# The four sums of left operands in each feed-forward block: GpSimd in place of VectorE

**Trace summary.** How to read it: one execution, slowest core, us unless ns; L and a number is a source line. 1 busy time by engine, 2 the same in 40 slices (tenths; PEclk the granted TensorE clock), 3 DMA queues, 4 the chain that set the end, 5 groups by cost and what they waited for, 6 DMA issues and landing times. The chain is left out here.

```text
span 1538.5 us, 18965 instructions
## 1 busy us (share of the span) xinstructions
PE 1510.3 (98%) x7072; PEld 1194.7 (78%) x7072; DVE 1037.7 (67%) x1555; ACT 594.8 (39%) x933; POOL 319.8 (21%) x336
## 2 busy tenths in 40 slices
PE   9999999999999999999999999998999999999998
PEld 9955766666578888888888888886788788878887
DVE  5545455545578767887778877789755866677664
ACT  5633233323334433343434434335433643363221
POOL 1332222222222232023221142201420024200000
PEclk9999999999999999999999999999999999999999
DMA  9677767666643445225443154314544545474442
GB/s 364 244 240 232 244 192 240 209 208 212 217 178 116 158 164 178 71 101 174 166 160 107 65 186 158 121 51 190 171 130 137 204 129 190 149 286 165 165 167 107
DMA packets 102378, 267.19 MB, mean 174 GB/s; under 512 B 11792, under 2 KB 30352, under 8 KB 98448
## 3 DMA queue, kind: packets, MB, share of 16 engines
q1 hardware_dynamic: 57072, 169.50, 32.7%
q0 software_dynamic: 23424, 79.71, 14.6%
q10 hardware_dynamic: 21792, 16.78, 3.3%
HBM read 169.44 MB, written 96.50 MB: 173 GB/s over the span
## 5 line engine op out<-in xcount | busy, mean ns | idle before, releaser
L896 PE MATMUL ps_o<-v_hi,pt_hi 128*128 128x512 f32 x512 | 205.6, 402 | 1.2 <-DVE v_stage L1486 1.2
L896 PE MATMUL ps_s<-m_hi,x_hi 128*128 128x512 f32 x512 | 200.6, 392 | 0.4 <-DVE m_lo L1461 0.4
L898 PE MATMUL ps_o<-v_hi,pt_lo 128*128 128x512 f32 x512 | 200.1, 391 | 0.0
L898 PE MATMUL ps_s<-m_hi,x_lo 128*128 128x512 f32 x512 | 199.5, 390 | 0.0
L897 PE MATMUL ps_o<-v_lo,pt_hi 128*128 128x512 f32 x512 | 199.5, 390 | 0.0
L897 PE MATMUL ps_s<-m_lo,x_hi 128*128 128x512 f32 x512 | 199.3, 389 | 0.0
L1521 DVE TENSOR_TENSOR probs<-ps_s,sbias 128x512 f32<-128x512 f32 x64 | 44.2, 690 | 131.8 <-PE ps_s L898 94.0
L1199 ACT ACTIVATE pt_hi<-ps_t 128x512 fp32r<-128x512 f32 x64 | 38.1, 596 | 238.8 <-PE ps_t L997 238.8
L1585 DVE TENSOR_TENSOR l_lo<-l_raw,l_hi 128x512 fp32r<-128x512 f32 x168 | 128.7, 811 | 0.1
L896 PE MATMUL ps_o<-r_hi,l_hi 128*128 128x512 f32 x288 | 114.1, 396 | 11.9 <-DVE l_lo L1585 7.2
L1554 DVE SCALAR_TENSOR_TENSOR acc<-ps_o,tanh_g,acc 128x512 f32<-128x512 f32 x128 | 93.3, 746 | 38.9 <-PE ps_o L898 38.9
(11 more groups left out here) (185 smaller groups left out, 2947.3 us busy)
## 6 DMA issues: line engine op xcount, KB each, us to landing
v_scratch<-v_stage POOLq DMA_DIRECT2D x96, 256.0 KB, 5.6
m_raw<-m_scratch SPq DMA_DIRECT2D x12, 2048.0 KB, 8.8
v_raw<-v_scratch SPq DMA_DIRECT2D x12, 2048.0 KB, 9.5
m_scratch<-m_stage POOLq DMA_DIRECT2D x48, 384.0 KB, 5.7
r_raw<-r_scratch SPq DMA_DIRECT2D x18, 1024.0 KB, 8.6
wo_ring<-wo SPq DMA_DIRECT2D x32, 512.0 KB, 5.6
l_raw<-w SPq DMA_DIRECT2D x64, 256.0 KB, 3.5
wq_ring<-wq_t SPq DMA_DIRECT2D x24, 512.0 KB, 4.5
```

Of the source, the lines that this page charges most:

```text
L896: pe.matmul(ps, w_hi_ap, m_hi_ap, start=first, stop=False, skip_group_check=resumed)
L898: return pe.matmul(ps, w_lo_ap, m_hi_ap, start=False, stop=final, skip_group_check=resumed)
```

**Starting point.**

- time, median of 3: 1541.46 us (1541.09 to 1544.28)
- profiled execution: 1540.32 us, span 1538.5 us
- TensorE matmul busy: 1510.3 us (98%)
- VectorE busy: 1037.7 us (67%)
- ScalarE busy: 594.8 us (39%)
- GpSimd busy: 319.8 us (21%)
- the four sums on VectorE, 24 times each: 16.6, 16.4, 18.6 and 19.1 us busy

**Reference program.**

```python
x = x + tanh(g_xattn) * cross_attention(layernorm(x), ctx)
h = layernorm(x)                               # 2048 x 1024, float32
x12 = einsum('bsk,mk->bsm', h, w12) + b12      # 2048 x 2048
x1, x2 = split(x12, 2, axis=-1)
x4 = silu(x1) * x2
x = x + tanh(g_ffn) * (einsum('bsm,nm->bsn', x4, w3) + b3)
```

**Modification.**

`mix_left`, the four sums, is moved from the instruction stream of VectorE to that of GpSimd, with the same waits. GpSimd takes it before its remaining work of the last batch (bias row, mix_x2) and before the mixing of w3, which are now spread over the blocks. VectorE waits for all four sums of a block before it makes that block's first low part.

```diff
+++ the GpSimd stream
-            for b in range(BATCH):
+            for b in range(BATCH - 1):
                 for k in range(2):
                     add_b3_and_store(b, k)
                     add_b3_and_store(b, k + 2)
...
-            for c in range(HC):
-                mix_w3(c)
+            for blk in range(BLOCKS):
+                mix_left(blk)
+                if blk in (1, 3):
+                    add_b3_and_store(BATCH - 1, blk // 2)
+                    add_b3_and_store(BATCH - 1, blk // 2 + 2)
+                if blk in (2, 4):
+                    mix_x2(BATCH - 1, blk // 2 - 1)
+                if GEN + 2 <= blk < GEN + 2 + HC:
+                    mix_w3(blk - GEN - 2)
+++ the VectorE stream
             def split_left_lo(blk, j):
                 s = left_slot(blk, j)
                 dve.wait_ge(left_hi_ready, PRODUCTS * blk + j + 1)
+                if j == 0:
+                    dve.wait_ge(left_mixed, 4 * blk + 4)
...
-                if n == NS - 4:
-                    mix_left(0)
...
                 if more:
-                    mix_left(blk + 1)
                     split_left_lo(blk + 1, 0)
                     split_left_lo(blk + 1, 1)
```

More of the change, by code:

```diff
@@ L847, in mix_w3, with mix_left @@
                     .then_inc(w3_mix_out, 16)
+            def mix_left(blk):
+                for n in range(len(RAW_LEFT)):
+                    pool.wait_ge(left_in[n], 16 * (blk + 1))
+                left = lambda j: l_raw[left_slot(blk, j)][:, :, :]
+                a11, a12, a21, a22 = [left(j) for j in RAW_LEFT]
+                s1, s2, s4 = left(2), left(3), left(4)
+                if blk == 0:
+                    pool.wait_ge(m_ready, (NI - 1) * MP)
+                for j in (2, 3, 4):
+                    free_left(pool, blk, j)
[5 more added lines that the diff above has]
+                nc.gpsimd.tensor_tensor(s4, a12, s2, ALU.subtract).then_inc(left_mixed, 1)
             scale_bo(1)
@@ L1562, in second_stats @@
                     done.then_inc(stats_ready, 1)
[L1564 to L1580, removed]
             def split_left_lo(blk, j):
```

**Estimate beforehand.** The prediction took TensorE to bound the kernel. Its terms, -5 + 1 + 5 + 3 + 3 = +7 us, of which 5 were kept, gave 1546.5 us, range 1536 to 1557 us.

**Effect.** New time over old: 1.0153, so slower.

The change made the kernel slower: 1564.95 us (median of 4 runs, 1564.22 to 1568.41) against 1541.33 us (1541.09 to 1544.28), a ratio of 1.0153 with a 95% interval of 1.0134 to 1.0173. That is 23.6 us. The prediction had the direction, but its range ended at 1557 us.

What follows compares the result with a forecast made beforehand.

Steps and rivals of the forecast that it cites:

- What bounds the kernel, and what freed VectorE time is worth: Whole kernel: TensorE bounds it, so the 2.55 us of VectorE work leaving each block count only where TensorE waits.
- Quiet blocks: Four GpSimd sums take 5.3 us, low parts in time by about 1 us; no cost mostly, 1 us where tiles land later.
- A gain of 5 us at block 1: TensorE's 7.16 us wait for block 1's first l_lo shrinks by 5 us, since GpSimd can make the sums earlier.
- Collisions in the early blocks, 5 us: Blocks 1 to 3: later low parts collide with GpSimd's bias rows and mix_x2, 1 to 2.5 us each, 5 us together.
- Collisions with mix_w3, 3 us: Four blocks with mix_w3 on GpSimd: low parts start nearly 3 us later into the collision, about 3 us in all.
- Changes of generation, 1.5 us each: At each of two changes of generation, right splits stand ahead of the block_sums: a cost of about 1.5 us.
- A sum of 7 us, of which 5 were kept, since waits overlap: Whole kernel: the terms -5 + 1 + 5 + 3 + 3 give +7 us, cut to 5 because waits overlap.

**Why the prediction was right about the side and wrong about the size.**

The main cause: the four sums of a block end 2.7 us later on GpSimd (5.3 us after the tiles land, against 2.55 on VectorE), and VectorE makes the block's low parts only behind them. That lateness is hidden in a quiet block, one in which nothing else of this kind runs (19.04 us from the first block_sum of one block to that of the next, before and after). It reaches TensorE, in part or in full, where the slack up to the third block_sum is used by something else: by GpSimd's next operations, with which VectorE's low parts take turns (9.2 us over five intervals, four of them with mix_w3), or by right splits ahead of the block_sum at the two changes of generation (8.8 us). With the sums back on VectorE in thirteen blocks and on GpSimd in eleven, the kernel took 1541.89 us, against 1540.34 us for the kernel before.

The growths hold more than waits. TensorE waited 15.9 us longer in all and was busy 8.1 us longer, about 5 us of that where its granted clock was below that of the kernel before (3.2 us at the second change of generation, 2.1 us from block 1 to block 4).

- **What bounds the kernel, and what freed VectorE time is worth.** It was said that TensorE bounds it and that VectorE's time counts only where TensorE waits. Right: VectorE is busy 48 us less and the kernel takes 23.6 us more.
- **Quiet blocks.** An estimate of 5.3 us for the four sums, with low parts in time, and nothing lost in most blocks. Right: 5.3 us, and 19.04 us a block. Where tiles land later, 1 us was allowed. The stretch behind block 17, with the sums on GpSimd in all its blocks, grew by 1.4 us; with only mix_w3 held back, which touches nothing there, it took 132.32 us, as in the kernel before (132.26), so the 1.4 us isn't shown to be a cost of the sums. The Trainium skill, in "GPSIMD Engine Reference", section 3.1, "Elementwise — side-by-side cycle accounting", has a tensor_tensor add over 2048 elements 1.96 times slower on GpSimd than on VectorE. The trace agrees roughly for 512: two sums start 1.25 us apart on GpSimd and 0.60 us on VectorE, a factor of 2.1.
- **A gain of 5 us at block 1.** TensorE's long wait for block 1's first low part was to shrink, because GpSimd would make the sums earlier. This step failed wholly: the interval from the first block_sum of block 0 to that of block 1 was 27.13 us and became 27.03. GpSimd did make them earlier, from 1062.76 us, when the tiles had landed, to 1067.91, where VectorE had made them from 1069.26 to 1076.55. But they ran beside VectorE's statistics, and GpSimd's bias row beside its right splits and first low parts. Timelines of VectorE and of TensorE of the changed kernel:

```profile
1062.65 0.17 DVE L1448 RECIPROCAL rstd<-rstd 128x4 f32<-128x4 f32 x1
1062.85 1.22 DVE L1450 TENSOR_TENSOR shift<-rstd 128x4 f32<-128x4 f32 x1
1064.10 1.22 DVE L1452 SCALAR_TENSOR_TENSOR shift<-shift,var_eps 128x4 f32<-128x4 f32 x1
...
1066.69 7.93 DVE L1602 TENSOR_TENSOR r_lo<-r_raw,r_hi 128x1024 fp32r<-128x1024 f32 x4
```

```profile
1070.23 0.47 PE L921 MATMUL ps_s<-r_hi,l_hi 128*128 128x512 f32 x1 [3.10 <-issue]
1077.42 0.80 PE L921 MATMUL ps_o<-r_hi,l_hi 128*128 128x512 f32 x1 [4.21 <-DVE l_lo L1594]
```

  and of VectorE of the kernel before:

```profile
1062.50 0.16 DVE L1425 TENSOR_TENSOR shift<-rstd 128x4 f32<-128x4 f32 x1
...
1064.60 4.74 DVE L1593 TENSOR_TENSOR r_lo<-r_raw,r_hi 128x1024 fp32r<-128x1024 f32 x4 [1.35 <-ACT r_hi L1215]
```

  Three operations on four columns took 1.22 us each, nearly as long as the GpSimd sum of 1.29 us beside them (in the kernel before 0.16), so the right splits start 2.1 us later, and the four take 7.93 us in place of 4.74. One wait of 7.16 us became two, 3.10 and 4.21. The profile names no releaser for the first; that it is for the late right splits is argued from the order of these rows. With the bias rows held back behind the low parts the second wait went and the interval fell to 21.74 us, but the next one grew by 2.8. Runs that changed nothing at this place took 27.03, 24.88 and 26.15 us there, so only the larger part of that fall is sure.
- **Collisions in the early blocks, 5 us.** Right in size: from the interval into block 2 to the one into block 4 the growth was -0.7, 3.8 and 2.2 us. That the collision with bias rows and mix_x2 makes it is only argued: with the bias rows alone held back the kernel took 1564.16 us, no less than the changed kernel, and mix_x2 was not held back in any run.
- **Collisions with mix_w3, 3 us.** Right mechanism, a third of the size: 9.2 us. Lateness without collision (mix_w3 held back until the low parts are made) left every interval at 19.04 us; collision without lateness is the kernel before, 19.04 us as well; both together gave 20.50, 21.62, 21.52 and 21.40 us. With all sums on VectorE and the fourth one merely made two times more in these blocks, the four intervals grew by 4.3 us together, so the cost doesn't need GpSimd to make the sums, though only about half of it was reproduced. The 3 us stand for 0.75 us a block. TensorE waits 1.14 us for the third block_sum in each of the four blocks, and in three of them another 0.69 to 0.86 us, because the first low part is late for product 0 of the next block too.
- **Changes of generation, 1.5 us each.** The two took 3.2 and 5.5 us more. The sums of five blocks are made around right splits there, and their intervals grew by 1.05, 2.70, 2.72, 1.64 and 1.16 us, where the term stood for one block at each change. With the sums back on VectorE in those five alone the two stretches fell from 130.9 to 122.6 us (122.2 before), and 2.9 us of needless VectorE work put ahead of the low parts there in the kernel before cost 13.1 us, with no GpSimd work near.
- **A sum of 7 us, of which 5 were kept, since waits overlap.** They don't: the places lie in different blocks. With the sums back on VectorE at the changes of generation, the stretch with mix_w3 still took 104.13 us (104.38 in the changed kernel), so one cost didn't hide the other.

So the costs were right in kind and the gain was not, and four terms of the sum were mis-sized. From the predicted +5 to the 24.9 us by which the span grew, 6.2 us are missing at mix_w3, 5.8 us at the changes of generation, 5.3 us at the gain that didn't come (the way to block 1 became 0.3 us longer, not 5 us shorter), and 2 us were taken off for overlap. The early and the quiet blocks make the last 0.7 us (all rounded).

The collision itself is what the Trainium skill states in "SBUF — State Buffer", section "Who interferes with whom", where GpSimd and VectorE share a pair of ports under an exclusive lock; its section "SBUF: two separate sides" adds that the one that comes second "fully blocks", and that a VectorE operation is concerned if it has two SBUF inputs and the GpSimd operation reads SBUF. The trace agrees: 4-column operations with two SBUF inputs stretch from 0.16 to 1.22 us, while the block_sum that reads one input from PSUM keeps its 0.68 us at 1314.29 in the middle of mix_w3.

**What to carry to other kernels.**

Work moved to a slower engine has to be priced by when its result is needed, block by block: the same 2.7 us cost next to nothing in eleven blocks (1.55 us for the whole kernel) and up to 2.7 us in one interval elsewhere. Look for two free things that use the same slack (a late operand, a slow neighbour), since each alone may show nothing in a trace. And moving VectorE work with two SBUF inputs to GpSimd didn't run it in parallel with VectorE's other such work: where both were busy, two low parts took 3.38 us in place of 1.29.

**What the runs showed of the hardware that I had not expected.**

- When both engines have such work queued, their times look as if they alternated one operation at a time: GpSimd's additions of 128x512 start 1.69 and 1.83 us apart in place of 1.25, and VectorE's low parts take about 1.7 us each in place of 0.65. Both lose.
- A short VectorE operation is not spared: with four columns it took 1.22 us in place of 0.16, nearly the 1.29 us of the GpSimd sum beside it.
- A longer wait of TensorE can cost more than its own length, through the clock. The mean granted clock was 0.95 of 2.4 GHz from block 14 to 17 of the changed kernel (1363.4 to 1429.7 us) and 1.00 in the same stretch of the kernel before. The 0.95 is two spells at 0.50, which is 1.2 GHz, of some 3.4 us each, near 1379 and near 1403 us. TensorE had just waited 2.30 and 2.70 us for a third block_sum; in the kernel before the waits at these two places were 0.27 and 1.96 us, and no spell followed. The 254 matmuls of the stretch were busy 61.13 us in place of 57.91, 3.2 of the 5.5 us of growth; half the clock for two spells of 3.4 us would cost 3.4 us, by my estimate from these rows. The other 2.3 us are the waits. The length of the wait doesn't settle it alone: in the kernel before, a wait of 1.83 us that ended at 1223.78 was followed by such a spell, and in the changed kernel one of 1.98 us that ended at 1150.52 was not.
